# Graph attention with residual and layer norm: the split of x moved ahead of the exponential on ScalarE and ahead of the lower probabilities on VectorE

### Which function is being tuned?

```python
# x: (8, 2048, 512) f32, adj: (8, 2048, 2048) int32, W: (512, 512), a: (1024, 1)
Wh = x @ W
s_i, s_j = Wh @ a[:512, 0], Wh @ a[512:, 0]
e = leaky(s_i[:, :, None] + s_j[:, None, :])          # slope 0.2
e = where(adj > 0, e, -9e15)
attention = softmax(e, axis=1)
h = leaky(einsum('bij,bjf->bif', attention, Wh))
out = layernorm(x + h, axis=-1)                       # eps 1e-5
```

### Which lines change?

In the regular steps, ScalarE writes the upper half of x ahead of the exponential instead of behind it, and VectorE writes the lower half of x ahead of the lower probabilities instead of behind the first half of the mask cast. The first tile of each graph (l == STEPS - SCORE) keeps its old place in both lists. No instruction is added or removed.

```diff
@@ ScalarE, step(b, l)
                 if real(b, l, SPLIT):
                     split_prob(*place(b, l + SPLIT))
                 rows(l - 1, IT - 1)
+                if real(b, l, SCORE) and l != STEPS - SCORE:
+                    split_x(*place(b, l + SCORE))
                 if real(b, l, SCORE):
                     exponential(*place(b, l + SCORE))
-                    for x_tile in x_tiles(b, l):
-                        split_x(*x_tile)
+                if real(b, l, SCORE) and l == STEPS - SCORE:
+                    split_x(*place(b, l + SCORE))
                 if spreads(b, l - 1) in range(GROUPS):
                     take_spread(b + 1, SPREADS[l - 1])
@@ VectorE, step(b, l)
                 if spreads(b, l - 1) == GROUPS:
                     scales(b + 1)
+                if real(b, l, SCORE) and l != STEPS - SCORE:
+                    low_x(*place(b, l + SCORE))
                 if real(b, l, SPLIT):
                     low_prob(*place(b, l + SPLIT))
                 rows(l, 0)
                 if real(b, l, CAST):
                     cast_mask(*place(b, l + CAST), 0)
                 if real(b, l, SCORE):
-                    for x_tile in x_tiles(b, l):
-                        low_x(*x_tile)
+                    if l == STEPS - SCORE:
+                        low_x(*place(b, l + SCORE))
                     invert(*place(b, l + SCORE))
                 rows(l, 1)
```

### What did one profiled run look like?

The page is one execution under the profiler, slowest core; times in us unless marked ns, Lnnn a source line. Parts: engine busy times, 40 slices in busy tenths (PEclk is TensorE's granted clock), DMA queues, the critical chain, the costliest instruction groups (busy, mean ns, idle before and its releaser), DMA issues.

```text
span 1746.0 us, 24314 instructions
## 1 busy us (share of the span) xinstructions
PE 1702.8 (98%) x7866; PEld 770.5 (44%) x7866; DVE 1508.3 (86%) x2345; ACT 1261.1 (72%) x1580; POOL 510.1 (29%) x465
## 2 busy tenths in 40 slices
PE   5999999999999999999999999999999999999998
PEld 3444444444444444444444444444444444444443
DVE  8989889798897989889897997979989699896748
ACT  7877579766797757976578766886669776697535
POOL 0003137120471305603065120741127310271002
PEclk9999999999999999999999999999999999999999
DMA  8998779977799777988779877897778987698415
GB/s 278 212 248 214 167 185 261 250 201 197 201 261 237 206 184 209 266 234 204 189 215 269 220 192 206 218 265 213 197 187 246 241 220 175 193 261 228 94 36 169
DMA packets 604654, 368.90 MB, mean 211 GB/s; under 512 B 407920, under 2 KB 538992, under 8 KB 604528
## 3 DMA queue, kind: packets, MB, share of 16 engines
q1 hardware_dynamic: 604528, 367.36, 80.0%
HBM read 235.14 MB, written 33.55 MB: 154 GB/s over the span
## 4 chain that ended last, share of the span: by engine, by line
PE 80%; DVE 7%; DMA 5%; issue 4%; ACT 3%; SPq 0%; DVEq 0%; ACTq 0%; POOLq 0%; POOL 0%
PE main L790 21%; PE main L792 21%; PE main L791 21%; PE proj L759 17%; DMA xt<-x_parts 2%; DVE prob_lo L987 1%; ACT acc L606 1%; DMA adj_sb<-in_adj 1%; DVE acc L1044 1%; DVE score L977 1%; DVE junk_d L899 1%; ACT acc L599 1%; DVE mask L1016 1%; DMA out_y<-acc 0%; DVE val_lo L999 0%
## 5 line engine op out<-in xcount | busy, mean ns | idle before, releaser
L790 PE MATMUL main<-val_hi,prob_hi 128*128 128x512 f16 x2032 | 770.5, 379 | 0.0
L792 PE MATMUL main<-val_hi,prob_lo 128*128 128x512 f16 x2032 | 770.1, 379 | 0.0
L791 PE MATMUL main<-val_lo,prob_hi 128*128 128x512 f16 x2032 | 770.1, 379 | 0.0
L759 PE MATMUL proj<-w_hi,xt 128*128 128x512 f16 x1024 | 328.2, 382 | 11.4 <-DVE val_lo L999 6.0
L987 DVE TENSOR_TENSOR prob_lo<-score,prob_hi 128x2048 f16<-128x2048 f32 x124 | 283.2, 2284 | 55.5 <-ACT prob_hi L561 55.5
L792 PEld LDWEIGHTS main<-val_hi,prob_lo 128*128 128x128 f16 x2032 | 198.8, 98 | 239.8
L790 PEld LDWEIGHTS main<-val_hi,prob_hi 128*128 128x128 f16 x2032 | 198.8, 98 | 237.6 <-issue 0.3
L791 PEld LDWEIGHTS main<-val_lo,prob_hi 128*128 128x128 f16 x2032 | 198.9, 98 | 235.9 <-issue 0.3
L1044 DVE TENSOR_TENSOR acc<-main,acc 128x512 f32<-128x512 f32 x384 | 260.6, 679 | 44.8 <-PE main L792 42.6
L977 DVE CUSTOM_DVE_ANT_0 score<-mask_t,score 128x2048 f32<-128x2048 bf16 x124 | 286.1, 2308 | 0.0
L561 ACT ACTIVATE prob_hi<-score 128x2048 f16<-128x2048 f32 x124 | 235.9, 1902 | 58.8 <-PE main L792 58.7
(11 more groups left out here) (101 smaller groups left out, 1384.5 us busy)
## 6 DMA issues: line engine op xcount, KB each, us to landing
adj_sb<-in_adj SPq DMA_DIRECT2D x256, 512.0 KB, 4.8
x_ring<-in_x SPq DMA_DIRECT2D x240, 256.0 KB, 5.2
x_sb<-in_x SPq DMA_DIRECT2D x123, 256.0 KB, 5.3
out_y<-acc SPq DMA_DIRECT2D x28, 768.0 KB, 3.9
out_y<-acc SPq DMA_DIRECT2D x21, 512.0 KB, 3.1
mask_t<-mask SPq DMA_TRANSPOSE x248, 3.3
prob_hi<-in_x SPq DMA_DIRECT2D x3, 1024.0 KB, 9.8
xt<-x_parts SPq DMA_TRANSPOSE x128, 3.8
```

Source lines behind the costliest of these rows:

```text
L759: last = nc.tensor.matmul(proj[:, :], xt[:, pt % 2, side, k * P:(k + 1) * P], r_[:, k, :], start=(k == 0 and n == 0), stop=(k == KT - 1 an ...
L790: nc.tensor.matmul(main[k][:, :], ph, val_hi[:, first + j, :], start=(j == 0), stop=False)
L791: nc.tensor.matmul(main[k][:, :], ph, val_lo[:, first + j, :], start=False, stop=False)
L792: last = nc.tensor.matmul(main[k][:, :], pl, val_hi[:, first + j, :], start=False, stop=(j == GT - 1))
```

### How fast was the old version?

| what | value |
|---|---|
| median of 3 runs | 1743.67 us |
| lowest, highest | 1743.15, 1747.61 us |
| profiled execution, its own time | 1747.83 us |
| profiled execution, its span | 1746.0 us |
| TensorE busy with matmuls | 1702.8 us, 98% |
| VectorE busy | 1508.3 us, 86% |
| ScalarE busy | 1261.1 us, 72% |
| GpSimd busy | 510.1 us, 29% |
| granted TensorE clock, mean | 0.997 of full speed |

### What was predicted before the run?

The prediction took TensorE to bound the kernel and summed 1743.7 - 1.5 + 0.5 to about 1743 us. It gave 8 in 10 for 1737 to 1748 us, with chances 0.12 faster, 0.76 within 0.3%, 0.12 slower.

### What happened to the run time?

Run time went up by 2.3%.

The kernel became slower: 1784.55 us (median of 5 runs, 1782.4 to 1789.16) against 1744.65 us for the kernel before in 5 runs. The ratio is 1.023, with a 95% interval of 1.0214 to 1.0246. The span of the profiled execution went from 1746.0 to 1782.2 us, by 36.2 us.

The account below looks back on a forecast made before the run.

Parts of the forecast that it names:

- TensorE bounds the kernel and waits little, and only the projection's wait for the transposed x could be fed: Whole kernel: TensorE busy 1702.8 of 1746.0 us; only its wait for xt could be fed, 5 to 8 us at stake.
- The lower x needs the upper x, so where VectorE already waits for ScalarE, 29 times, the lower probabilities come about 1.4 us later; TensorE shows no wait for them, so this costs 0 to 1 us: VectorE's lower probabilities: about 1.4 us later in 29 steps where it already waits for ScalarE; charged 0 to 1 us.
- The transposes that TensorE waits for are held by a store in the same queue, which waits for normalised rows that ScalarE writes late: SyncE queue near 496 us: transpose at 496.68 stood behind a store at 496.18; an earlier split does not release it directly.
- The split of x slips into ScalarE's gap, a gain of 1 to 2 us: ScalarE: the 0.7 us split fits waits for the largest score, gaining likely 1 to 2 us, at most 5 to 8.
- The strongest way to slower: VectorE, 86% busy, loses 0.7 us in 29 steps, passes a third or more to TensorE through late row sums: 1750 us.

### Why was the prediction wrong?

**The main cause.** With the lower half of x ahead of them on VectorE in all regular steps of a graph but one, the lower probabilities finish late, and ScalarE's rectified scores of two tiles on go into the same score buffer (there are two), so they must wait for the reading to end. That wait was 6.4 us in 7 steps before, between 200 and 1690 us, and 123.4 us in 101 steps after. When the lower probabilities read another array, so that ScalarE need not wait, and every instruction stayed in its new place, the kernel took 1746.4 us, against 1784.55 us with the change and 1744.7 us before. When only the two neighbours on VectorE were swapped back, lower probabilities first and lower x right behind, it took 1742.1 us.

**"TensorE bounds the kernel and waits little, and only the projection's wait for the transposed x could be fed": right for the kernel before, but it was taken for slack, and one wait was left out.** TensorE was 98% busy before and 96% after. Its wait for the transposed x went from 5.4 to 25.2 us, and that for the rows of the sums, which VectorE makes too, from 2.5 to 11.4 us. The slack beside it was thinner than its own waits showed.

**"The lower x needs the upper x, so where VectorE already waits for ScalarE, 29 times, the lower probabilities come about 1.4 us later; TensorE shows no wait for them, so this costs 0 to 1 us": this step failed.** It was wrong twice. First, the lower probabilities were followed only to TensorE. The other engine that waits for them is ScalarE, which overwrites the score buffer that they read, and that term was put at nothing. Second, the delay was counted in 29 steps, but the lower x stands ahead of the lower probabilities in all regular steps of a graph but one, and ScalarE waited for them in 101 steps, some 1.2 us on average. Both could be read from the trace of the kernel before. The row "ACT score L538 <- DVE prob_lo L987: 6.4, 7, 0.9" named the second reader, though not its slack: those seven waits all lie in the one step of a graph whose order was kept. The slack stood in the timeline, where in six of the 16 steps of a graph ScalarE began to overwrite the buffer 0.06 to 0.08 us after the lower probabilities were done.

**A wait of ScalarE is not yet a loss.** With the lower x right behind the lower probabilities, or back at its old place, ScalarE still waited for them 31.9 or 33.0 us, in 65 or 68 steps, and the kernel lost nothing. With the order of before in two steps of a graph it waited 95.9 us and the loss was 9 us. So the loss is not the sum of the waits; most of it arose where the wait was longest.

**What was missed beside it: two steps of a graph are worse than the plain one.** In the second and third step of the next graph (l = 17 and 18) ScalarE copies a row block between the upper probabilities and the split of x, so VectorE stood 2.24 and 1.62 us idle for the upper x. The delayed lower probabilities then ran beside GpSimd's residual adds and took 3.36 us instead of 2.28 us; this befell 14 of 124, two in each of seven turns from graph to graph, and none before. ScalarE waited 2.28 and 2.91 us, though it had had 0.9 us of slack there before. With the order of before in these two steps alone the kernel took 1754.3 us: they carry 30 of the 40 us. With GpSimd's adds cut to 8 of 512 columns it took 1760.7 us, and the two stretches of TensorE behind these steps grew by 2.7 us in seven turns instead of 20.0 us. So the collision makes the loss larger, by at most 24 us (the cut also shortens the way to the stores), but is not the cause. The Trainium skill, page "SBUF — State Buffer", section "SBUF: two separate sides", has VectorE instructions with two SBUF inputs and GpSimd instructions that read SBUF contend for one port pair, an exclusive lock that goes to the one that starts first. The trace agrees: the lower probabilities, which read two SBUF tensors, grew by 1.08 us, and three adds beside them took 6.2 us instead of 5.1 us. Before the change, with the lower probabilities first, it was GpSimd that stood: an instruction on 128x3 elements took 1.82 us beside them and ended 0.06 us after them, where it took 0.19 us without them.

**"The transposes that TensorE waits for are held by a store in the same queue, which waits for normalised rows that ScalarE writes late": right, and by the traces it is the way on which the loss travels to TensorE.** The late rectified scores push ScalarE's scaling and normalising back; the store waits for them, the transpose stands behind the store, and TensorE behind the transpose. In the step near 500 us the transpose of one tile went out at 509.04 us before and at 514.43 us after, each 0.5 us behind the store, so 5.4 us later, while the projection of the tile ahead of it had moved by only 3.05 us, from 501.28 to 504.33 us. TensorE then waited 1.61 us for that tile. The prediction used this chain to argue that an earlier split gains nothing, but did not ask what a later ScalarE would do to it. This chain is read from the traces; no run took the store out of the queue.

**Why the lateness lasts.** Past the turn VectorE has three or four sum tiles in each step and no idle time; in the trace after, its steps there are 13.07 us long and then 13.40 us, as in the trace before, against 12.95 us and then 13.63 us for TensorE. So it can hardly catch up, and the rows of the sums reach TensorE up to 1.9 us late in the steps behind. TensorE's steps of tiles 11 to 13 hold 14.4 us of the 39.4 us by which the regular steps grew. With the order of before in steps 17 and 18 they still grew by 6.4 us, with 8.2 us of waits for the rows of the sums. So somewhat more than half of the 14.4 us comes from those two steps, and the rest from the others; this path through the sums is read from the traces, and no run took it out alone.

**The clock.** Behind four of TensorE's six longest waits in the regular steps (the six took 1.87 to 2.22 us) it was granted 0.50, its 1.2 GHz level, for one stretch each, and the step took some 1.7 us longer. These are 6.8 us of the loss in the profiled execution, where the kernel before had no such stretch between 100 and 1740 us, and the prediction had no term for them.

**"The split of x slips into ScalarE's gap, a gain of 1 to 2 us": the gap shrank, but the gain is not shown to come from it.** With ScalarE's half of the change alone its wait for the largest score fell from 222.9 to 180.7 us over the whole span, and the time stayed the same, with a ratio of 0.9996 (0.9987 to 1.0005). With the lower x right behind the lower probabilities as well, the ratio was 0.9988 (0.9978 to 0.9997), about 2 us of gain. That is the size that was forecast, but it took a place of the lower x that is neither that of before nor that of the change.

**The strongest way to slower** was set at 1750 us and named VectorE's lateness handed on to TensorE through the row sums. The direction was right, and late row sums were a part of it (8.9 us more of TensorE's waits). But VectorE's own lateness was not the source, and the size was too small: VectorE stood just as long idle (98.1 us) in the kernel whose lower probabilities read another array, and that took 1746.4 us.

### What carries over to other kernels?

Before moving an instruction down an engine's list, list everyone who waits for its end: those who read what it writes, and also those who overwrite what it reads. A row in the waits, even a short one, names such a dependency, but not the slack of the steps that do not wait: read that from the timeline, as the time between the end of the one and the start of the other. And do not add up the waits of an engine that is not the bottleneck: 32 us of them cost nothing here, and 123 us cost 40 us. Look at the special steps one by one (turns between graphs, copies, stores, other engines' adds), since there two delays met and three quarters of the loss arose, and keep an instruction that waits for another engine behind the one that others wait for.

### What did the runs show of the hardware that was not expected?

A single wait of about 2 us in an otherwise saturated TensorE was followed by a stretch at a granted clock of 0.50 in four cases of six (waits of 1.87, 1.90, 1.94 and 2.02 us), and not in two (2.12 and 2.22 us); none of the three waits of 1.61 to 1.63 us was. With GpSimd's adds cut, a wait of 1.70 us was followed by one as well, and with the order of before in two steps, a wait of 1.71 us was not. A VectorE instruction with two SBUF inputs of 128x2048 took 3.35 to 3.36 us beside GpSimd's tensor adds and 2.27 to 2.31 us without them. Where it came first, GpSimd's instruction on 128x3 elements stood beside it instead, 1.82 us for one of 0.19 us.
